# Three layers of attention in one kernel: last queries behind the feed-forward, rows added by TensorE, chunk copies dealt anew

**Trace summary.** How to read it: one execution, slowest core, us unless ns; L and a number is a source line. 1 busy time by engine, 2 the same in 40 slices (tenths; PEclk the granted TensorE clock), 3 DMA queues, 4 the chain that set the end, 5 groups by cost and what they waited for, 6 DMA issues and landing times.

```text
span 231.8 us, 8745 instructions; the slowest of 8 cores (231.2 to 231.8 us)
## 1 busy us (share of the span) xinstructions
PE 218.3 (94%) x3796; PEld 200.7 (87%) x3796; DVE 175.5 (76%) x366; ACT 158.0 (68%) x281; POOL 86.4 (37%) x94
## 2 busy tenths in 40 slices
PE   7799999999999999999999999979999999999891
PEld 7688998999998999999999799869889989788780
DVE  2757988578779868858968945757889387978985
ACT  2568987788677678687867868499458618816481
POOL 2018858626443230641544220407046032031352
PEclk9999999999999999999999999999999999999997
DMA  6679333034005000000000000000000000000002
GB/s 134 114 227 253 83 121 68 4 91 141 3 8 180 3 3 0 6 0 4 4 3 3 3 3 0 3 3 3 0 3 4 0 3 1 3 0 25 3 13 59
DMA packets 5768, 9.16 MB, mean 39 GB/s; under 512 B 1473, under 2 KB 3521, under 8 KB 5730
## 3 DMA queue, kind: packets, MB, share of 16 engines
q1 hardware_dynamic: 5730, 8.60, 14.0%
HBM read 8.07 MB, written 0.52 MB: 37 GB/s over the span
## 4 chain that ended last, share of the span: by engine, by line
PE 76%; DVE 14%; issue 5%; ACT 3%; POOL 1%; POOLq 0%; DVEq 0%; ACTq 0%
PE ps_ring L255 13%; PE ps_ring L256 11%; PE ps_ring L257 11%; PE ps_ring L706 10%; PE ps_o L669 7%; PE ps_ring L638 6%; PE ps_s L612 5%; PE ps_ring L566 3%; PE ps_s L627 2%; PE ps_o L518 2%; DVE smax L1108 2%; PE ps_ring L535 2%; PE ps_ring L542 2%; DVE prob L1115 1%; DVE qk L935 1%
## 5 line engine op out<-in xcount | busy, mean ns | idle before, releaser
L1249 POOL TENSOR_TENSOR prob<-prob,ssum 128x1024 f32<-128x1024 f32 (+1 forms) x24 | 38.7, 1616 | 82.8 <-DVE ssum L1122 82.8
L824 ACT ACTIVATE qk<-ps_ring 128x512 f32<-128x512 f32 (+1 forms) x73 | 43.2, 594 | 17.5 <-PE ps_ring L257 15.2
L824 ACT ACTIVATE vt<-ps_ring 128x512 f32<-128x512 f32 x48 | 27.8, 595 | 3.0 <-PE ps_ring L257 1.7
L854 ACT ACTIVATE prob<-prob 128x1024 f32<-128x1024 f32 (+1 forms) x24 | 22.0, 916 | 11.0 <-DVE prob L1115 10.9
L1108 DVE TENSOR_REDUCE smax<-ps_s 128x16 f32<-128x1024 f32 (+1 forms) x24 | 25.0, 1042 | 4.5 <-PE ps_s L612 3.2
L1120 DVE TENSOR_REDUCE ssum<-prob 128x16 f32<-128x1024 f32 (+1 forms) x24 | 24.7, 1030 | 4.8 <-ACT prob L854 4.8
L1115 DVE TENSOR_TENSOR prob<-ps_s,smax 128x1024 f32<-128x1024 f32 (+1 forms) x24 | 25.1, 1045 | 0.7
L1014 DVE TENSOR_TENSOR ot_lo<-ps_o,ot_hi 128x512 fp32r<-128x512 f32 x32 | 20.5, 681 | 2.1 <-ACT ot_hi L824 2.0
L638 PE MATMUL ps_ring<-ident,prob 128*128 128x128 f32 x160 | 21.5, 273 | 0.0
L255 PE MATMUL ps_ring<-xt_hi,w_self_lo 128*128 128x256 f32 x64 | 19.1, 299 | 2.1 <-DVE xt_lo L958 1.1
L824 ACT ACTIVATE ot_hi<-ps_o 128x512 fp32r<-128x512 f32 x32 | 17.3, 595 | 4.2 <-PE ps_o L669 4.1
(11 more groups left out here) (147 smaller groups left out, 637.6 us busy)
## 6 DMA issues: line engine op xcount, KB each, us to landing
wo_raw<-in_wo SPq DMA_DIRECT2D x2, 512.0 KB, 6.9
raw_a<-in_wqk SPq DMA_DIRECT2D x3, 256.0 KB, 5.9
raw_a<-in_wv SPq DMA_DIRECT2D x1, 512.0 KB, 6.4
raw_b<-in_wq SPq DMA_DIRECT2D x1, 512.0 KB, 6.5
raw_a<-in_wq SPq DMA_DIRECT2D x1, 512.0 KB, 4.6
raw_b<-in_w_geglu SPq DMA_DIRECT2D x1, 512.0 KB, 4.6
raw_b<-in_wo SPq DMA_DIRECT2D x1, 512.0 KB, 5.5
kt<-in_ctx SPq DMA_DIRECT2D x1, 384.0 KB, 7.0
```

The lines of the kernel that those rows point to most:

```text
L824: return act.activation(dst, src, ACT.Copy)
L1249: pool.tensor_tensor(p, p, ssum[:, u % 2, 0:a.heads].unsqueeze(2).to_broadcast([P, a.heads, SEQ]), ALU.mult).then_inc(prob_ready, 1)
```

**Old kernel.**

| what | before |
|---|---|
| time, three runs | 235.09 us median, 233.14 to 259.44 |
| time of the profiled execution | 233.62 us |
| its span (slowest core) | 231.8 us |
| TensorE busy | 218.3 us (94%) |
| VectorE busy | 175.5 us (76%) |
| ScalarE busy | 158.0 us (68%) |
| GpSimd busy | 86.4 us (37%) |
| chain that ended last, by engine | PE 76%, DVE 14%, issue 5%, ACT 3% |
| mean granted clock of the eight cores | 0.993 to 0.999 |

**Task.**

```python
# L0: x is (128, 64, 128), 128 sequences of 64 rows; the context is (128, 64, 96)
x = cross_attention(layer_norm(x, ln1_g, ln1_b), layer_norm(x, ln1_g, ln1_b), wq1, wk1, wv1, wo1, bo1) + x  # 16 heads of 64
x = cross_attention(layer_norm(x, ln2_g, ln2_b), context, wq2, wk2, wv2, wo2, bo2) + x                      # 16 heads of 64
x = geglu_ffn(layer_norm(x, ln3_g, ln3_b), w_geglu, b_geglu, w_ffout, b_ffout) + x   # (x Wup + b) * gelu(x Wgate + b), then down
# L1: 8 heads of 128, keys and values from the context, mask over keys
score = einsum('bhqd,bhkd->bhqk', Q, K) / sqrt(128); score = where(mask, score, -inf)
out = einsum('bhqk,bhkd->bqhd', softmax(score), V).reshape(B, -1, H * D) @ Wo + img_embed
return (out - mean(out)) * rsqrt(var(out) + EPS) * gamma + beta
```

**Patch.**

- In steps 7 to 9 the third chunk of the next group's last-layer queries is multiplied behind the two up products of the feed-forward rather than ahead of them. ScalarE copies it out for every group (before: VectorE for groups 0 to 2).
- The second chunk of group 0's last-layer queries, copied by ScalarE before, is copied by VectorE, as in the other groups.
- Of the eight chunks of the first group of self-attention, ScalarE copies 0, 1, 3, 5 and 7 (before: 0, 2, 4, 6 and 7), VectorE the others.
- The residual of the last layer is made in one way for all four groups. For groups 2 and 3 TensorE already added the rows of `x` by a product with the identity, ScalarE copied the odd heads' sums, and VectorE added the even heads' sums in two operations. For groups 0 and 1 VectorE did four additions, each of 64 x 256; now they follow the others.

```diff
     if late(v):
-        uses = q[0:1] + ffn + q[1:2] if p == 1 else val + q + ffn
+        uses = ffn + q if p == 1 else val + q + ffn
...
         if attn(use[1]) is LAST:
-
-            return use[2] == 0 or use[2] >= 2 and ffn_group(use[1] - 1) is None or use[1] == LAST.first and use[2] == 1
-        return use[2] % 2 == 0 or use[1] > 0 or use[2] == 7
+            return use[2] != 1
+
+        return use[2] in (0, 1, 3, 5, 7) or use[1] > 0
...
         def odd_total(g, tiles):
 
-            return 2 * (g + 1 - (NG - 1) + tiles[0])
+            return 2 * (g + tiles[0])
...
-                if joined(v):
-                    for e in range(2):
-                        part = slice(64 * e, 64 * e + 64)
-                        pe.matmul(last_bank(u)[0:64, e * HALF + p * D:e * HALF + (p + 1) * D], ident[part, part],
-                                  x[part, group(v) * TPG + p, :], start=True, stop=False)
+                for e in range(2):
+
+                    part = slice(64 * e, 64 * e + 64)
+                    pe.matmul(last_bank(u)[0:64, e * HALF + p * D:e * HALF + (p + 1) * D], ident[part, part],
+                              x[part, group(v) * TPG + p, :], start=True, stop=False)
...
-                                           start=(m == 0 and (c == 1 or not joined(v))), stop=(m == 3))
+                                           start=(m == 0 and c == 1), stop=(m == 3))
...
-                        for use in q[0:1]:
-                            queries(use)
                         if ffn:
                             gate_or_up(("up", f, 0))
                             gate_or_up(("up", f, 1))
-                        for use in q[1:2]:
+                        for use in q:
                             queries(use)
...
-                    if (v, s) == (LAST_STEP, 1):
+                    if s == 1 and LAST.first < v <= LAST_STEP:
                         odd_heads(v - 1, range(TPG))
...
-                if joined(v):
-
-                    for e in range(2):
-                        dst = flat(orow[64 * e:64 * e + 64, g, tiles[0]:tiles[0] + n, :])
-                        dve.wait_ge(odd_copied, odd_total(g, tiles) + e + 1)
-                        ins = dve.tensor_tensor(dst, bank[0:64, e * HALF + at:e * HALF + at + n * D], dst, ALU.add)
-                    ins.then_inc(resid_done, 1)
-                    return
-                for c in range(2):
-                    for e in range(2):
-                        rows = slice(64 * e, 64 * e + 64)
-                        dst = flat(orow[rows, g, tiles[0]:tiles[0] + n, :])
-                        ins = dve.tensor_tensor(dst, bank[64 * c:64 * c + 64, e * HALF + at:e * HALF + at + n * D],
-                                                dst if c else flat(x[rows, g * TPG + tiles[0]:g * TPG + tiles[0] + n, :]), ALU.add)
-                        if c == 0:
-                            ins.then_inc(half_added, 1)
-                    if c == 0:
-                        dve.wait_ge(half_added, 2 * (g + 1))
+
+                for e in range(2):
+                    dst = flat(orow[64 * e:64 * e + 64, g, tiles[0]:tiles[0] + n, :])
+                    dve.wait_ge(odd_copied, odd_total(g, tiles) + e + 1)
+                    ins = dve.tensor_tensor(dst, bank[0:64, e * HALF + at:e * HALF + at + n * D], dst, ALU.add)
                 ins.then_inc(resid_done, 1)
```

More of the change, by code:

```diff
@@ L94 @@
 LAST_STEP = LAST.first + NG - 1
-def joined(v):
-    return LAST_STEP - 1 <= v <= LAST_STEP
 def norm_slots(m):
@@ L377, in build @@
         pv_done, ot_high, ot_low = sem("pv_done"), sem("ot_high"), sem("ot_low")
-        half_added, odd_copied, resid_done = sem("half_added"), sem("odd_copied"), sem("resid_done")
+        odd_copied, resid_done = sem("odd_copied"), sem("resid_done")
         stat, var_ready, scaled_ready, rstd_ready = sem("stat"), sem("var_ready"), sem("scaled_ready"), sem("rstd_ready")
```

**After the run.** Change in run time: -0.65%.

The changed kernel takes 232.14 us (median of nine runs, 231.96 to 232.48), the kernel before 233.47 us in the nine runs that stand beside them (233.14 to 259.44). Some runs, whatever the kernel, take about 17 us or more longer than the rest (the 259.44 here), in the recorded ones with a granted clock under 0.9 on two or more cores; the ratios leave them out, the medians of times do not. The ratio is 0.9935, 95% interval 0.9914 to 0.9956, so 1.5 us are gained, with 1.0 to 2.0 us as the interval; the two medians lie 1.3 us apart. The profiled execution took 232.21 us.

What follows compares the result with a forecast made beforehand. The prediction took TensorE to set the pace, so only its short waits for VectorE could be won back. Waits 1.8 + residual 0.6 + start 0.2 - identity products 0.8 = 1.8 us gained: 232.3 us, range 230.3 to 234.5 us.

Steps and rivals of the forecast that it cites:

- the three waits would vanish, for 1.8 us: Before the feed-forward's last product: TensorE's waits of 0.52 and 0.80 us vanish, plus about 0.5 us a step ahead; 1.8 us.
- the 0.6 us for the shorter residual: Last layer's residual: TensorE's one wait for VectorE's additions, 0.61 us, goes when they are halved; about 0.6 us gained.
- The cost of the identity products, 0.8 us: Two identity products in each of four more units, 0.2 to 0.3 us for three on TensorE's path, cost 0.8 us.
- one of 0.2: Last layer's residual: 0.6 us gained by halving it on VectorE, against 0.8 us for identity products on TensorE.
- The 0.2 us at the start: Kernel start: TensorE waits 0.97 us for VectorE's second chunk copy; ScalarE can finish it some 0.2 us earlier.
- the queries moved to VectorE in step 7 would give nothing: Step ahead of last layer: row split released 1.2 us sooner, but the queries' bank comes free no earlier; nothing counted.
- the forecast of 1.8 us: Whole kernel: total gain from waits 1.8, residual 0.6 and start 0.2, less 0.8 for identity products; 1.8 us.
- The time of 232.3 us: Whole kernel: predicted time, from two of three earlier times, 233 and 235 us; range 230.3 to 234.5 us.
- The strongest way to slower, 236 us: VectorE's 1.40 us query copy holds the values' bank, delaying shift and exponent; with four pairs at 0.33 us, 236 us.

**Why the total was right and one of its terms was not.**

The main cause of the gain is that TensorE no longer waits for VectorE before the feed-forward's last product in the three steps around the start of the last layer. In the trace before, these waits were 0.50, 0.52 and 0.80 us; after, none is left. With the new order and ScalarE's copies alone, everything else as before, the kernel took 231.61 us (ratio 0.9902), and the stretch from step 7 to the last arithmetic shrank by 2.06 us, against 1.44 us with the whole change.

- That the three waits would vanish, for 1.8 us, was right and a little low: 2.06 us. Behind the first of them stood a smaller one: with VectorE free earlier, TensorE's loads of the probabilities that it turns no longer wait 0.18 us for GpSimd.
- Either half would have removed most of it, which the prediction did not look at. The new order alone gave 1.31 us (232.42 us), as VectorE's copy then delays its softmax sums and TensorE waits 0.52 us for the next addition; ScalarE's copies alone gave 1.63 us (231.97 us).
- The step that failed is the 0.6 us for the shorter residual. The prediction took TensorE's wait of 0.61 us for VectorE's additions as time that would come back whole; about 0.2 us came back. With the residual changed alone, 0.04 us of that wait is left. But the next scores on TensorE need ScalarE's query copies, and in the kernel before these ended only 0.28 us ahead of the scores; now TensorE waits 0.29 us for them. VectorE's next softmax sum likewise waits 1.01 us for ScalarE's exponents. Two ways led to the same scores, over VectorE's additions and over ScalarE's copies, and only one was shortened.
- The cost of the identity products, 0.8 us, was sized about right. A unit's identity pair and head sums take 1.24 us where the head sums alone took 1.03: 0.21 us a pair, 0.84 us for four. With the old residual (four additions on VectorE for groups 0 and 1) put back into the changed kernel, the second softmax maximum of step 10 came 0.75 us earlier, counted from step 7, and the last arithmetic 0.59 us (the kernel's time, 232.27 us, does not show it, as its last output store landed late). With the residual alone in the kernel before, the stretch got only 0.16 us longer, as two pairs then fall into waits that are still there (of 0.52 and 0.80 us, 0.32 and 0.59 are left). The residual is thus a loss of 0.59 us where the prediction had one of 0.2.
- The 0.2 us at the start was right in size: 0.21 us with the chunk copies changed alone, with an uncertainty of the same order.
- That the queries moved to VectorE in step 7 would give nothing was right: the row split came 1.2 us earlier, and TensorE then waited 0.97 us for that copy. Two kernels that differ in the last stretch by this copy alone took 79.33 and 79.30 us for that stretch.

So 2.06 us, the 0.15 us by which the changed kernel comes earlier to step 7, and the loss of 0.59 us make 1.62 us, for the 1.5 us measured. That the forecast of 1.8 us came close is in part luck: a gain set too low by 0.3 us stood beside a net loss set too low by 0.4. The time of 232.3 us came close for a second such reason: it started from the middle of 233 and 235 us, where nine runs put the kernel before at 233.47.

The strongest way to slower, 236 us, did not come about: the copy on VectorE cost TensorE a wait of 0.97 us in place of one of 1.19 us.

**What to carry to other kernels.**

Before a wait is booked as gain, follow what hangs on its end one step further: does another chain end at the same place or just behind it (here ScalarE's query copies, 0.28 us ahead of the scores that need them), or is the engine's own next work held by something else? Work put on the engine that sets the pace is free only while that engine waits. Once another part of the same change removes the waits, it costs its full length: the new residual cost 0.16 us alone and 0.59 us beside the other edits. So parts that are nearly neutral alone have to be judged with the rest in place. When a step serves two engines, try the cheapest single edit first: one line that moved the copies gave 1.63 of the 2.06 us.

**What the hardware showed that was not expected.**

Two kernels took 0.7 and 1.1 us longer between their last arithmetic and their end, and at least 0.4 us longer on every core: 3.06 us with the residual changed alone and 3.40 us with the old residual in the changed kernel, where the six others had 2.33 to 2.40. In these two, on every core of them, the last load on the DMA queue that the profile calls `instruction` (q14, 8 KB) starts 1.0 to 1.4 us behind the start of the last row scaling, in the middle of the last output store. In the six others it starts 0.1 to 0.3 us ahead of the scaling, at its very start on a single core, or over 3 us behind. On one core of the old residual's execution the 64 KB store lands after 2.9 us, in place of 1.6 in the changed kernel. On the sixteen cores of the two, the time to the end also grows with that of the load's packet: 2.8 to 3.1 us where the packet took 0.42 to 0.52 us, 3.4 to 3.8 us where it took 1.3 to 1.7. This is a coincidence seen in traces; no run moved the load by itself, and what sets its moment was not tried. If the load is the cause, an edit can be charged with about 1 us that has nothing to do with its work: the residual alone came out 1.1 us slower, and only 0.2 us of that lie ahead of the last row scaling.
